# Where the eight attention steps stand around two expert passes: all ahead of the first

### What does this kernel compute?

```python
x = query                                    # 16 x 256 tokens of 128
xn = _layernorm(x)
# attention branch: q and v projections, Haar wavelet transform over the tokens (three levels),
# products of the coefficients, inverse transform, output projection
s = _L0_attn_ref(xn, W_qkv, b_qkv, W_out, b_out, weight_q, weight_v)

def _L0_ffn_ref(x, gate_W, gate_b, W1, b1, W2, b2, ln_gamma, ln_beta):   # on xn
    gate_weights = softmax(x @ gate_W + gate_b)
    topk_vals, topk_idx = top_k(gate_weights, 2)         # 2 of 8 experts
    boost = x
    for i in range(2):
        eo = expert[topk_idx[i]](boost)                  # relu(x @ W1 + b1) @ W2 + b2, hidden 256
        outs.append(eo)
        if i == 0:
            boost = boost + 0.5 * eo
    fused = sum(topk_vals[i] * outs[i] for i in range(2))
    return layer_norm(x + fused, ln_gamma, ln_beta)

return x + s * silu(_L0_ffn_ref(xn, ...))
```

### Which lines change?

Three constants change. All eight steps are issued ahead of the first pass on TensorE, ScalarE and VectorE. None stands between the passes. In the tail, `tail_order` has only the leftover of the eighth step (its output and inverse Haar matmuls), and the gates after it. The places of the table computations on VectorE (`tile_table(1)` after the last step ahead of the pass) follow.

```diff
--- before.py
+++ after.py
@@ -29,14 +29,14 @@
 RING = 8
 PER_LOAD = 20
 NORM_V = (5, 2, 2, 2)
-BEFORE = 4
-BETWEEN = 5
+BEFORE = 8
+BETWEEN = 8
 WARM_START = 14
 WARM_GATE = 4
 POOL_GATES = (0, 2, 4)
 GATE_N = 64
 
-GATE_FROM = 6
+GATE_FROM = 8
 LN_GROUPS = ((0, 1), (1, 2), (2, GROUPS))
 TABLE = 48
 W1_COLS = H + 2
```

### What does the profiler show before the change?

How to read it: one execution, slowest core, us unless ns; L and a number is a source line. 1 busy time by engine, 2 the same in 40 slices (tenths; PEclk the granted TensorE clock), 3 DMA queues, 4 the chain that set the end, 5 groups by cost and what they waited for, 6 DMA issues and landing times.

```text
span 209.1 us, 4834 instructions
## 1 busy us (share of the span) xinstructions
PE 169.2 (81%) x1134; PEld 140.4 (67%) x1134; DVE 133.0 (64%) x731; ACT 135.7 (65%) x454; POOL 118.2 (57%) x124
## 2 busy tenths in 40 slices
PE   6749698999974999999994929999989997953600
PEld 2348677966634999999993509999979996430300
DVE  1979958265843466666753021999989999416780
ACT  2484682136443999999994316999989995707500
POOL 1000777777760377777777700277777777727620
PEclk9955965569997899999998585999999999995855
DMA  6999211115954265665633034365655531029751
GB/s 181 293 262 252 88 55 58 52 54 158 198 111 90 64 162 155 169 150 141 164 123 108 7 85 119 85 178 157 163 162 148 158 91 52 14 60 313 231 150 50
DMA packets 34881, 27.76 MB, mean 133 GB/s; under 512 B 5638, under 2 KB 32147, under 8 KB 34854
## 3 DMA queue, kind: packets, MB, share of 16 engines
q1 hardware_dynamic: 29750, 18.41, 35.5%
q0 software_dynamic: 4144, 8.50, 12.1%
q10 hardware_dynamic: 960, 0.55, 0.9%
HBM read 15.05 MB, written 13.77 MB: 138 GB/s over the span
## 4 chain that ended last, share of the span: by engine, by line
PE 34%; DVE 27%; DMA 12%; issue 11%; POOL 9%; ACT 3%; SPq 1%; DVEq 0%; POOLq 0%; ACTq 0%
PE bank L578 10%; PE bank L588 9%; PE bank L465 5%; DMA row_in<-rows 4%; DVE st L1025 4%; POOL rows L422 4%; DVE res L1020 4%; DVE row_out L1043 3%; POOL z_by_token L432 3%; PE bank L571 3%; POOL rows L432 2%; DMA rows<-row_out,place 2%; DVE stats L800 2%; DVE top_at L833 2%; DMA x<-in_query 2%
## 5 line engine op out<-in xcount | busy, mean ns | idle before, releaser
L741 ACT ACTIVATE hid<-bank,w 128x128 f32<-128x128 f32 x156 | 51.2, 398 | 4.4 <-PE bank L578 3.7
L578 PE MATMUL bank<-et,w 128*128 128x128 f32 x312 | 53.8, 297 | 0.0
L432 POOL DMA_INDIRECT z_by_token<-row_out,place x39 | 38.9, 997 | 25.2 <-DVE row_out L1043 18.5
L588 PE MATMUL bank<-w_sb,hid 128*128 x312 | 50.2, 284 | 0.2 <-ACT hid L741 0.2
L432 POOL DMA_INDIRECT rows<-row_out,place x39 | 37.9, 973 | 20.9 <-DVE row_out L1005 14.2
L422 POOL DMA_INDIRECT rows<-rows,slot x32 | 31.7, 989 | 28.4 <-DVE slot L873 19.6
L578 PEld LDWEIGHTS bank<-et,w 128*128 128x128 f32 x312 | 43.3, 201 | 0.9
L588 PEld LDWEIGHTS bank<-w_sb,hid 128*128 128x128 f32 x312 | 42.1, 196 | 1.6 <-issue 0.9
L732 ACT ACTIVATE w<-w_all 128x258 f32 x78 | 35.5, 454 | 5.3 <-issue 5.3
L571 PE MATMUL bank<-consts_sb,row_in 128*128 128x128 f32 x78 | 22.8, 293 | 9.1 <-DMA row_in<-rows 8.9
L734 ACT ACTIVATE et<-bank 128x128 f32<-128x128 f32 x78 | 24.1, 309 | 5.9 <-PE bank L571 5.9
(11 more groups left out here) (109 smaller groups left out, 293.7 us busy)
## 6 DMA issues: line engine op xcount, KB each, us to landing
row_in<-rows SPq DMA_DIRECT2D x39, 129.0 KB, 2.3
row_in<-rows SPq DMA_DIRECT2D x39, 66.0 KB, 2.0
z<-z_by_token SPq DMA_DIRECT2D x8, 256.0 KB, 5.0
out<-z SPq DMA_DIRECT2D x8, 256.0 KB, 2.2
x<-in_query SPq DMA_DIRECT2D x3, 512.0 KB, 7.5
rows<-pad_sb SPq DMA_DIRECT2D x9, 129.0 KB, 4.4
w_all<-in_w SPq DMA_DIRECT2D x1, 1024.0 KB, 8.8
rows<-row_out,place POOLq DMA_INDIRECT x39
```

Of the source, the lines that this page charges most:

```text
L432: pool.indirect_dma_start(out=dst[:, :], out_offset=bass.IndirectOffsetOnAxis(ap=place[j][:, 0:1], axis=0), in_=row_out[j][:, 0:width], in ...
L578: mm = pe.matmul(cols(ps_h[j % 2], c), cols(w1[j % 4], c), et[j % 2][:, :], start=True, stop=True)
L588: pe.matmul(o, cols(hid[j % 2], c), w2[:, bass.ds(expert * 2 * P + c * P, P)], start=(c == 0), stop=False)
L741: ins = act.activation(cols(hid[j % 2], c), cols(ps_h[j % 2], c), ACT.Relu, bias=w1[j % 4][:, H + c:H + c + 1])
```

### How fast was the old version?

| what | value |
|---|---|
| time, median of 3 runs | 210.46 us (210.09 to 211.0) |
| the profiled execution | 211.34 us, span 209.1 us |
| busy: PE, DVE, ACT, POOL | 169.2, 133.0, 135.7, 118.2 us |
| mean granted TensorE clock | 0.853 of full speed |
| chain that ended last, by engine | PE 34%; DVE 27%; DMA 12%; issue 11%; POOL 9% |

### What did the forecast say?

GpSimd's row of indirect scatters, not TensorE, was taken to bound both passes. The sum was 210.5 + 11.5 (delay) - 2.8 (tail) = 219.2 us; the prediction was 219.0 us, range 216.0 to 221.5.

### What happened to the run time?

New time over old: 1.0525, so slower.

The changed kernel took 221.88 us (median of 4 runs, 221.19 to 225.39) where the kernel before took 210.28 us. The ratio is 1.0525, with a 95% interval from 1.0449 to 1.0601. Timed once more on another occasion the ratio was 1.0504 (1.0425 to 1.0584). It is slower by 5%, about 11 us. It stands beside 211.34 us and a span of 209.1 us before.

The account below looks back on a forecast made before the run.

Parts of the forecast that it names:

- the step between the passes: Between the expert passes: the attention step there hides behind GpSimd's scatters, so taking it away gains nothing.
- The delay of the first pass: Start of first pass: four more 3.7 us steps against 3.7 us slack; 12.8 us later, 11.5 us from the scatters on.
- the table's reading: TensorE and ScalarE before the first pass: 2.78 us of issue, mostly behind the last matmul, so the pass starts near 78.0 us.
- The credit for a clock that stays up: First pass's start: a shorter gap keeps TensorE's clock higher, giving back about 1.3 of 5.7 us to the first scatter.
- the tail: After the second pass's last scatter: three steps go, and VectorE gets back 2.8 us of its time outside gate operations.
- The way in which it could have come out faster: Moved steps wholly on the path, about 7 us between passes and 11 us in tail: 204 us; chance of faster 0.03.

Follow-up runs that it names:

- four steps between: The kernel before with the tail's three attention steps moved between the passes: four ahead of the first pass, four between, none in the tail; 216.92 us, ratio 1.0331.

### Why was the prediction right in direction and 2 us short in size?

**The main cause is that the first expert pass now waits for attention.** In the changed kernel TensorE's attention ended at 74.65 us and its table was read by 77.34 us, where the pass began. The DMAs that scatter the rows for this pass, and that had set its start, were all issued by 60.7 us. In the kernel before the pass began at 65.24 us. Every later mark up to the last scatter of the second pass is late by nearly the same amount (10.99 us at the first scatter, 10.83 us at the last), because GpSimd issues one indirect scatter per 1.28 us through the first pass, whenever it begins. With the fifth step alone put ahead of the first pass the kernel slowed by 0.7% (0.2 to 1.2%).

**What was taken away had cost nothing.** The prediction said that the step between the passes hid behind the scatters. This held: with that step moved away, the second pass began 4.95 us after the last scatter, and before 5.03 us. A kernel with the four later attention steps left out altogether, and the first four where they were, ran at 0.9994 (0.9955 to 1.0033) of the time before. So by the interval at most 0.9 us of the four later steps' work was on the path: the fifth ran while GpSimd drained the first pass's scatters, and the last three for the most part while it drained those of the second. By the ratios (1.0504 and 0.9994, each to the kernel before timed beside it) the four extra steps ahead of the first pass cost 10.7 us.

**The delay of the first pass was forecast at 12.8 us, and at 11.5 us from the first scatter on. It came out at 12.1 and 11.0 us, and this is closer than the terms behind it.** The prediction let TensorE's attention end at 76.4 us and put 1.6 us of the table's reading behind it. Attention ended at 74.65 us, 1.75 us sooner, and the reading took 2.69 us with nothing over it, 1.1 us more. The two errors partly cancelled. The four steps took 3.7 us each, as read from the tail. What varied from run to run was when TensorE came to them. With four steps ahead of the pass, the profiled executions show between 3.25 and 5.75 us of idle time behind attention, and the prediction had 3.7 us from one of them. The granted clock in the stretch from 40 to 50 us was 0.74 in the kernel before and 0.90 in the changed one.

**The credit for a clock that stays up was counted as 1.3 us, and that it came was luck.** In the execution whose times are given above it was 1.1 us: after 2.69 us without a matmul the granted clock stayed at 1.00 (full speed, 2.4 GHz) from 75 to 80 us, and the first scatter followed the first matmul by 4.57 us, where before it was 5.68 us. In another execution of the same code the clock fell after 2.60 us, to a mean of 0.55 from 80 to 85 us (the lower level is 1.2 GHz), and it took 5.88 us. There the delay was 12.9 us. The changed kernel with all gates on VectorE, which has the same instructions up to the gates, also took 5.88 us. The Trainium skill, TensorE: Matmul & The Clock Gate, Part 1, says that the number of slow matmuls at a kernel's start varies from run to run of one kernel, and these traces agree for the start of a pass.

**The term that was mis-sized is the tail: 2.8 us forecast, 0.9 us measured.** The prediction took the gates on VectorE as 9.6 us of the 12.9 us between the first gate and the last, and gave back 2.8 of the other 3.3 us, with 0.5 us off for more contention. But three of eight gates run on GpSimd, and with attention gone from the tail the two engines' gate operations met more. VectorE's ten operations took 12.1 us, 2.5 us more. In the changed kernel a GpSimd operation ran from 203.04 to 204.75 us and VectorE's from 203.58 to 205.30 us, then the next pair from 204.83 to 206.42 us and from 205.33 to 206.97 us: VectorE's ended 0.55 us after GpSimd's each time, and took 1.6 to 1.7 us instead of 0.69 us. With all eight gates on VectorE its sixteen operations took 11.0 us at 0.69 us each, and the last gate ended 2.2 us sooner after the last scatter. That kernel ran at 1.0226 (1.0123 to 1.0329) of the time before, 5.8 us below the changed kernel; 3.5 us of this came behind the last gate and have another cause. The Trainium skill, SBUF — State Buffer, section "SBUF: two separate sides", says that a VectorE operation with two inputs in SBUF and a GpSimd operation that reads SBUF exclude each other for the whole instruction. The pairs here fit that roughly: one followed the other every 1.67 us in the mean, more than either takes without the other (0.69 and 1.26 us) and somewhat less than the two together.

**The sum.** With 10.8 us of delay at the last scatter and 0.9 us given back, the profiled executions differ by 10.0 us (221.31 and 211.34 us). The timed ratios, 1.0525 and 1.0504, make it 10.6 to 11.0 us; the profiled execution of the kernel before was 1 us above that kernel's median. The prediction had 11.5 less 2.8, which is 8.7 us: 219.0 us, in a range from 216.0 to 221.5 us. The median of 221.88 us lies 0.4 us above that range, and the ratio of 1.0525 on the 210.46 us of before makes 221.5 us, its upper end. The direction held, and so did the mechanism: late attention delays the first pass, and nothing is gained between the passes. What the emptied tail gives back was counted too high by about 2 us. The way in which it could have come out faster, that the moved steps had been on the path where they stood, is ruled out by the kernel that leaves them out.

**What stays open.** How much of the spread of 2 us between executions of the same code comes from the clock in the first stage was not isolated. Nor was the reason for the closing wait of 3.7 us at the end of the program, which is 0.2 us when GpSimd has no gates. The kernel before was not run with all its gates on VectorE, so what they would save there is not shown.

### What carries over to other kernels?

Before work that fills gaps is moved, ask of each gap who ends it. If another engine's backlog does (here one scatter per 1.28 us), the filler is free there and can only cost elsewhere, and the dearest of the places tried is ahead of the stage that starts that backlog: four steps of 14.8 us there delayed it by 13.1 us, where between the passes they delayed the second pass by 8.4 us. A kernel that leaves the filler out shows what it costs. Where two engines share element-wise work at the end, price it by its duration when both are busy.

### What did the runs show of the hardware that was not expected?

- In the changed kernel, giving GpSimd three of eight gates made the tail longer, not shorter: VectorE alone did all sixteen 128x512 operations in 11.0 us, and its ten beside GpSimd's six took 12.1 us.
- Taking GpSimd's gates away shortened the closing wait behind the last gate from 3.7 to 0.2 us, and the time from the last gate to the end of the span from 6.1 to 2.6 us.
- TensorE and ScalarE each show 2.6 to 2.8 us of issue where they read their tables of 39 entries into registers ahead of the first pass (2.2 and 2.4 us ahead of the second pass with four steps between). On TensorE nothing overlapped it once attention ended late.
- A pause of 2.6 to 2.7 us on TensorE was followed by a fall of the granted clock in some executions (to 0.55 from 80 to 85 us) and not in others (1.00 there).
